# Expert rows returned through device memory, the second expert stage unrolled over four weight buffers, and the value products of attention put side by side

## The edit

In the attention loop all four value products of head s-1 are issued together behind the V projection; before, the first two alternated with the last two transposes.

In both expert stages a tile's result is copied from PSUM to `y_out` and stored in `tokens_at`, over the input rows of that tile. When all but the last one (stage one, `BACK[0]` = 10) or two (stage two, `BACK[1]` = 9) tiles are stored, GpSimd gathers the rows by token into `xn` with four indirect DMAs, and VectorE adds them to X. A token whose row is in a later tile reads a row of zeros and is served by `combine`, which runs only for these last tiles. The identity products that put X into the four banks are gone.

The second expert stage is written out for its 11 tiles. It has four weight buffers instead of two, alternates its gate and up banks, and issues `gate_up` of tile t ahead of `down` of tile t-1.

```diff
+        BACK = (TILES - 1, TILES - 2)
+        puts = [overlay(f"put{n}", at * 2 * KB, [P, T], F32R) for n, at in enumerate((40, 36))]
+        y_out = part(35, D)
...
+        NF = 4
+        wg = [part(at, KD, I1) for at in (17, 48, 0, 6)]
...
             # SyncE, first expert stage
+            def store_rows(l, t):
+                wait_in_loop(y_written[l], t + 2)
+                dst = tokens_at[l].rearrange("(t p) d -> t p d", p=P)
...
+                sp.dma_start(dst, y_out).then_inc(y_stored[l], 16)
             def tile_loads(t, e):
                 token_rows(0, t)
                 for q in range(4):
...
                     quarter_loads(e, q)
+                store_rows(0, t - 1)
...
             # SyncE, second expert stage
             for n in range(2):
-                sp.wait_ge(down_done, n + 1)
+                small_loads(n, n)
+            tiles3.wait_ready(sp, ("o4", B - 1))
+            for n in range(2, NF):
                 small_loads(n, n)
...
-            token_rows(1, 1)
-            with sp.Fori(1, E // 2) as i:
-                for n in range(2):
-                    token_rows(1, i * 2 + n)
-                    wait_in_loop(down_done, i * 2 + n + 1)
-                    small_loads(n, i * 2 + n)
...
+            for t in range(1, TILES + 1):
                 token_rows(1, t)
-                sp.wait_ge(down_done, t + 1)
-                small_loads(t % 2, ...)
+                if t >= 2 and t - 2 < BACK[1]:
+                    sp.wait_ge(down_done, t - 1)
...
+                    if t + 2 < TILES:
...
+                        small_loads((t + 2) % NF, e)
+                    store_rows(1, t - 2)
...
             # GpSimd
+            def rows_to_tokens(l):
+                pool.wait_ge(scattered[l], 16 * B)
+                pool.wait_ge(back_known[l], 1)
+                pool.wait_ge(y_stored[l], 16 + BACK[l] * 16)
+                for b in range(B):
+                    pool.indirect_dma_start(xn[:, b], None, tokens_at[l],
+                                            bass.IndirectOffsetOnAxis(ap=back_int[:, b:b + 1], axis=0))\
+                        .then_inc(rows_back[l], 16)
...
             # VectorE
+            def rows_out(l, t):
+                dve.wait_ge(y_stored[l], t * 16 + 16)
+                dve.tensor_copy(y_out, ps[:, 2]).then_inc(y_written[l], 1)
...
+            def add_rows(l):
+                dve.wait_ge(rows_back[l], 16 * B)
+                for b in range(B):
+                    ins = dve.tensor_tensor(X[:, b], X[:, b], xn[:, b], ALU.add)
+                last_step(ins)
...
             # TensorE, attention
                 if before:
-                    values(s - 1, (s - 1) % H, (s - 1) // 4, 0)
                     turn_probs(s - 1, 2)
-                    values(s - 1, (s - 1) % H, (s - 1) // 4, 1)
                     turn_probs(s - 1, 3)
...
                 if before:
-                    values(s - 1, (s - 1) % H, (s - 1) // 4, 2)
-                    values(s - 1, (s - 1) % H, (s - 1) // 4, 3)
+                    for q in range(4):
+                        values(s - 1, (s - 1) % H, (s - 1) // 4, q)
...
             # TensorE, first expert stage
             for b in range(B):
-                pe.matmul(ps[:, 4 + b], ident[:], X[:, b], start=True, stop=False)
-                pe.matmul(ps[:, 4 + b], onehotT[:, b * P:(b + 1) * P], b2, start=False, stop=True)
+                pe.matmul(ps[:, 4 + b], onehotT[:, b * P:(b + 1) * P], b2, start=True, stop=True)
...
-                    if q == 0:
-                        combine(0, t)
                     project(t, q)
-            combine(0, TILES)
+            combine(0, 0, False)
...
             # TensorE, second expert stage (before: gate and up, turn_tokens, combine, down)
+            for t in range(TILES):
+                gate_up(t)
+                if t + 1 < TILES:
+                    turn_tokens(1, t + 1)
+                if t >= 1:
+                    down(t - 1)
+            combine(1, 0, True)
+            down(TILES - 1)
+            combine(1, 1, False)
```

More of the change, by code:

```diff
@@ L229, in build @@
         pick = part(39, B, P)
-        put = overlay("put", 40 * 2 * KB, [P, T], F32R)
+        BACK = (TILES - 1, TILES - 2)
+        puts = [overlay(f"put{n}", at * 2 * KB, [P, T], F32R) for n, at in enumerate((40, 36))]
+        y_out = part(35, D)
         y_hi = overlay("y_hi", 41 * 2 * KB, [P, D], F32R)
@@ L237, in build @@
         zeros = overlay("zeros", 84 * KB, [P, D])
+        back_row = overlay("back_row", 182 * KB + 256, [P, 3, B])
+        back_int = overlay("back_int", 182 * KB + 384, [P, B], mybir.dt.int32)
         slot_int = overlay("slot_int", 182 * KB + 128, [P, B], mybir.dt.int32)
@@ L251, in build @@
         ident_r = overlay("ident_r", 179 * KB + 512, [P, P], F32R)
[L253 to L257, removed]
+        NF = 4
+        wg = [part(at, KD, I1) for at in (17, 48, 0, 6)]
+        wu = [part(at, KD, I1) for at in (19, 50, 2, 8)]
+        wd = [part(at, IB, D) for at in (21, 52, 4, 10)]
+        sgF = [part(at, IB, P)[:] for at in (25, 26)]
+        huF = [part(at, IB, P)[:] for at in (12, 13)]
         ps = ctx.enter_context(nc.psum_tensor("ps", [P, 8, 512], F32))
@@ L286, in build @@
         masks_made = sem("masks_made")
-        pool_step = sem("pool_step")
         q_ready = sem("q_ready")
@@ L338, in build @@
         put_ready = [sem("put_ready0"), sem("put_ready1")]
-        tile_step = [sem("tile_step0"), sem("tile_step1")]
         gathered = [sem("gathered0"), sem("gathered1")]
@@ L351, in build @@
         combined = [sem("combined0"), sem("combined1")]
-        x_copied = sem("x_copied")
-        out_copied = [sem("out_copied_act"), sem("out_copied_dve")]
+        y_stored = [sem("y_stored0"), sem("y_stored1")]
+        back_known = [sem("back_known0"), sem("back_known1")]
+        rows_back = [sem("rows_back0"), sem("rows_back1")]
+        x_added = sem("x_added")
         mask_rounded = sem("mask_rounded")
@@ L362, in build @@
         row0_written = sem("row0_written")
-        wF_loaded = [sem("wF_loaded0"), sem("wF_loaded1")]
+        wF_loaded = [sem(f"wF_loaded{n}") for n in range(NF)]
         choice_ready = sem("choice_ready")
@@ L555, in token_rows @@
                 sp.dma_start(rows_in, src).then_inc(rows_in_loaded[l], 16)
+            def store_rows(l, t):
+                wait_in_loop(y_written[l], t + 2)
+                dst = tokens_at[l].rearrange("(t p) d -> t p d", p=P)
+                dst = dst[t] if isinstance(t, int) else dst[bass.ds(t, 1)].rearrange("o p d -> (o p) d")
+                sp.dma_start(dst, y_out).then_inc(y_stored[l], 16)
             def tile_loads(t, e):
@@ L590, in _ @@
             tiles3.wait_read(sp, "slot_row")
-            token_rows(1, 1)
-            with sp.Fori(1, E // 2) as i:
-                for n in range(2):
-                    token_rows(1, i * 2 + n)
-                    wait_in_loop(down_done, i * 2 + n + 1)
-                    small_loads(n, i * 2 + n)
-            sp.wait_ge(experts_known[1], 1)
-            for t in range(E, TILES):
-                token_rows(1, t)
-                sp.wait_ge(down_done, t + 1)
-                small_loads(t % 2, sp.value_load(expert_int[0:1, t - E:t - E + 1], min_val=0, max_val=E - 1))
-            token_rows(1, TILES)
+            for t in range(1, TILES + 1):
+                token_rows(1, t)
+                if t >= 2 and t - 2 < BACK[1]:
+                    sp.wait_ge(down_done, t - 1)
+                    if t + 2 == E:
+                        sp.wait_ge(experts_known[1], 1)
+                    if t + 2 < TILES:
+                        e = t + 2 if t + 2 < E else sp.value_load(expert_int[0:1, t + 2 - E:t + 3 - E], min_val=0, max_val=E - 1)
+                        small_loads((t + 2) % NF, e)
+                    store_rows(1, t - 2)
             for b in range(B):
-                sp.wait_ge(out_copied[b % 2], b // 2 + 1)
+                sp.wait_ge(x_added, B + b + 1)
                 sp.dma_start(out[b], X[:, b]).then_inc(stored, 16)
@@ L705, in _ @@
             scatter_tokens(0)
+            rows_to_tokens(0)
             for st in ("3", "4"):
@@ L714, in _ @@
             scatter_tokens(1)
+            rows_to_tokens(1)
         @block.scalar
@@ L883, in _ @@
                 tile_tokens(0, t + 1)
-            act.wait_ge(combined[0], TILES + 1)
-            for b in range(B):
-                act.activation(X[:, b], ps[:, 4 + b], ACT.Copy).then_inc(x_copied, 1)
             def small_attention(st, norm, kbias, wait_w):
@@ L962, in gate @@
                 act.wait_ge(gu_tile, t * 2 + 1)
-                act.wait_ge(hu_ready, t + 1)
-                act.activation(sgF, ps[:, 0, 0:IB * P].rearrange("p (m s) -> p m s", m=IB), ACT.Sigmoid)\
+                if t >= 2:
+                    act.wait_ge(hu_ready, t - 1)
+                act.activation(sgF[t % 2], ps[:, 4 * (t % 2), 0:IB * P].rearrange("p (m s) -> p m s", m=IB), ACT.Sigmoid)\
```

(127 more changed lines are left out.)

## The computation

```python
# layer 0, first attention: x attends to ctx (4 x 2048 tokens), 16 heads of width 32
scores = einsum('bhqd,bhkd->bhqk', Q / sqrt(32), K)
attn = einsum('bhqk,bhkd->bhqd', stable_softmax(scores), V)
...
# layer 0, last stage: each token goes to one of 8 experts
#   hidden 2048 wide (w1, b1), back to 512 (w2, b2), added to the token
...
# layer 1, last stage: each token goes to one of 8 experts
#   h = silu(x @ w_gate.T) * (x @ w_up.T)      256 wide
#   y = h @ w_down.T                           512 wide, added to the token
```

## The kernel as it stood

| | |
|---|---|
| median of 3 runs | 1592.35 us (1587.66 to 1594.04) |
| the profiled execution, its own time | 1588.54 us |
| its span | 1586.8 us |
| TensorE busy | 1482.6 us, 93% of the span |
| VectorE / ScalarE / GpSimd busy | 782.0 / 604.9 / 208.6 us |
| DMA, mean over the span | 116 GB/s |
| chain of waits, share of TensorE | 88% |
| attention, 100 to 500 us | TensorE busy 400.00 of 400 us, DMA share 0.18 |
| first expert stage, 1190 to 1230 us | TensorE busy 40.00 of 40 us, DMA share 0.85, 331 GB/s |
| second expert stage, 1500 to 1587 us | TensorE busy 79.23 of 87 us, DMA share 0.56, 202 GB/s |

### One profiled run, no edit

One profiled execution on the slowest core, in us unless ns is written; L12 is line 12 of the kernel. 1 busy time (PEld: TensorE's weight loads), 2 busy tenths in 40 slices (PEclk: granted clock), 3 DMA queues, 4 the chain that ended last, 5 costly groups with the idle time before them and its releaser, 6 DMA issues.

```text
span 1586.8 us, 26045 instructions
## 1 busy us (share of the span) xinstructions
PE 1482.6 (93%) x10532; PEld 1113.1 (70%) x10532; DVE 782.0 (49%) x1244; ACT 604.9 (38%) x1098; POOL 208.6 (13%) x360
## 2 busy tenths in 40 slices
PE   7999999999999999988988889999999898877898
PEld 4877777777777777744457469999999645444686
DVE  5244554554455544453867235555655426355333
ACT  4244544454444544452434014444444225143011
POOL 4212321222121301100030010000000004022100
PEclk9999999999999999999998879999999899999799
DMA  5151311141103111051002516878888300200264
GB/s 227 31 210 54 107 28 25 25 133 28 26 23 107 28 28 25 24 213 61 1 0 109 210 34 266 320 303 319 321 308 330 149 0 1 80 1 1 86 232 165
DMA packets 43130, 184.00 MB, mean 116 GB/s; under 512 B 7576, under 2 KB 7704, under 8 KB 27680
## 3 DMA queue, kind: packets, MB, share of 16 engines
q1 hardware_dynamic: 42400, 180.62, 31.3%
q0 software_dynamic: 640, 2.10, 0.3%
HBM read 156.47 MB, written 9.44 MB: 105 GB/s over the span
## 4 chain that ended last, share of the span: by engine, by line
PE 88%; DVE 6%; ACT 2%; POOL 2%; issue 1%; DMA 1%; SPq 0%; DVEq 0%; ACTq 0%
PE ps L1553 10%; PE ps L1555 10%; PE ps L1554 10%; PE ps L1793 10%; PE ps L1596 9%; PE ps L1528 8%; PE ps L1520 7%; PE ps L1587 5%; PE ps L1607 5%; PE ps L1784 3%; PE ps L1934 2%; POOL arena L712 2%; PE ps L1512 1%; PE ps L1941 1%; DVE sums L1418 1%
## 5 line engine op out<-in xcount | busy, mean ns | idle before, releaser
L1072 DVE TENSOR_REDUCE negmax<-ps 128x1 f32<-128x1024 f32 x128 | 150.9, 1220 | 64.1 <-PE ps L1587 64.0
L1793 PEld LDWEIGHTS ps<-arena,w1q 128*128 128x128 f32 x1408 | 162.2, 192 | 3.3 <-issue 0.8
L1793 PE MATMUL ps<-arena,w1q 128*128 128x128 f32 x1408 | 162.6, 275 | 0.0
L1596 PEld LDWEIGHTS ps<-ident,probs 128*128 128x128 f32 x1024 | 108.3, 140 | 73.6 <-issue 73.2
L1080 DVE COPY probsT<-ps 128x512 f32<-128x512 f32 x128 | 87.8, 686 | 144.2 <-PE ps L1596 144.2
L1596 PE MATMUL ps<-ident,probs 128*128 128x128 f32 x1024 | 153.9, 283 | 0.1
L769 ACT ACTIVATE probs<-ps,negmax 128x1024 f32<-128x1024 f32 x128 | 141.5, 1111 | 25.6 <-PE ps L1596 25.5
L1553 PE MATMUL ps<-w_hi,ctx_hi 128*128 128x256 f32 x512 | 149.3, 292 | 0.8 <-ACT K_tile L757 0.8
L1555 PE MATMUL ps<-w_hi,ctx_lo 128*128 128x256 f32 x512 | 144.9, 283 | 0.0
L1554 PE MATMUL ps<-w_lo,ctx_hi 128*128 128x256 f32 x512 | 144.8, 283 | 0.0
L1366 DVE TENSOR_TENSOR w_lo<-arena,w_hi 128x2048 fp32r<-128x2048 f32 x44 | 100.8, 2290 | 75.0 <-ACT w_hi L877 75.0
(11 more groups left out here) (255 smaller groups left out, 2525.8 us busy)
## 6 DMA issues: line engine op xcount, KB each, us to landing
w1q<-in_w SPq DMA_DIRECT2D x44, 1026.0 KB, 5.6
arena<-in_w SPq DMA_DIRECT2D x44, 1024.0 KB, 7.7
ctx_raw<-in_ctxT SPq DMA_DIRECT2D x16, 1024.0 KB, 5.1
K_rows<-K_tile SPq DMA_DIRECT2D x256, 64.0 KB, 2.0
tokens_at<-zeros SPq DMA_DIRECT2D x24, 256.0 KB, 3.1
arena<-tokens_at SPq DMA_DIRECT2D x22, 256.0 KB, 4.3
arena<-in_wg SPq DMA_DIRECT2D x11, 512.0 KB, 3.9
arena<-in_wu SPq DMA_DIRECT2D x11, 512.0 KB, 4.8
```

The source lines that it names most:

```text
L1072: ins = dve.tensor_reduce(negmax[:, i % 2, 1 + c:2 + c], ps[:, 2 * c:2 * c + 2], AX.XY, ALU.max)
L1596: ins = pe.transpose(ps[:, 4 + q % 2, (c % 4) * P:(c % 4 + 1) * P], probs[:, c * P:(c + 1) * P], ident[:])
L1793: ins = pe.matmul(ps[:, q % 2, m * P:(m + 1) * P], w1q[q][:, k * FQ + m * P:k * FQ + (m + 1) * P], xg[:, k], start=(k == 0), stop=(k == KD ...
```

## Forecast, written ahead of the run

TensorE was taken to bound the kernel everywhere the change acts, until another queue becomes longer. Attention -22, first-stage combines -20, identity products -7, stage ends +3, second expert stage +12 make -34 us: 1558 us, range 1536 to 1578.

## Measured

Run time went down by 0.94%.

The changed kernel takes 1577.29 us (median of 6 runs), the kernel before 1592.09 us. The ratio is 0.9906, with a 95% interval of 0.9881 to 0.993: faster by about 15 us, where 34 us were forecast. The direction is the forecast one and the time lies just inside the upper end of the range of 1536 to 1578 us, but the larger part of the expected gain did not arrive. The profiled execution spans 1573.9 us, 12.9 us less than the one of before.

The account below looks back on a forecast made before the run.

Parts of the forecast that it names:

- Attention, -22 us by standing the value products together: Attention: two value quarters per head lose 0.15 us each standing alone; with the transposes 0.35 us, times 64 heads, -22 us.
- First expert stage, -20 us for 11 combines: First expert stage: 11 of 12 combines go, 1.85 us each, -20 us; loads must run about a tenth faster than 331 GB/s.
- Identity products, -7 us: Both expert stages: the identity products go, 3.4 us each, -7 us.
- +3 us at the stage ends: Ends of the two expert stages: VectorE alone adds the banks to X, +3 us.
- Second expert stage, +12 us: Second expert stage: period near 10 us, seven tiles lose 2.4 us each, four gain less than 2 each; +12 us with tail.
- The strongest way to the other side: Whole kernel: reordered values gain nothing, first stage stays at 27 us per tile, second's rows' wait 12 us per tile; about 1610 us.

## Looking back

### Why the prediction was wrong: one term out of five, and it was three times too small

**The main cause.** In the two traces the change gained 50 us ahead of the second expert stage and lost 37 us in it, a net of 13 (15 by the medians, 1592 to 1577), where 34 us were forecast. The loss comes from the order in which SyncE issues its transfers there: the 256 KB of rows that the next tile needs stand behind 1.5 MB of weights, which are for the tile after that one, and behind a 256 KB store. With the rows' read issued first, behind the same products and with the same bytes, the kernel took 1527.7 us, 47 to 50 us less. The seven tiles that load weights took 13.2 us each instead of 7.6 before the change, and 7.2 with the reads first; the rows landed 6.1 us after issue, against 3.3 before the change and 2.8 with the reads first.

Point by point:

- **Attention, -22 us by standing the value products together: right.** The trace of the changed kernel shows -24.1 us, and that edit alone took the kernel of before from 1589.6 to 1564.0 us (ratio 0.984). A value quarter between two groups of transposes held TensorE's queue for 0.36 us, a further one behind another for 0.21 us. The products are 32 columns wide and the transposes 128. The Trainium skill states, in "TensorEngine Tiling (Array Packing)", Key Properties, that a change of tiling mode drains the engine. The 0.15 us of each lone quarter agree with this; whether a drain is what costs them was not tested apart from the order.
- **First expert stage, -20 us for 11 combines, with the loads able to run a tenth faster: right.** A tile went from 27.6 to 25.8 us, and all DMA, with the stores added, from 317 to 345 GB/s between 1000 and 1150 us, with TensorE busy all the time. Eight products of the same size put back into each tile made it 27.6 us again and cost the kernel 18 us (22 by the ratios). No sign that the stores cost TensorE anything there.
- **Identity products, -7 us, and +3 us at the stage ends: right within a few us.** The first expert stage with its four identity products gained 23.8 us. The stretch behind it gained 1.8 us: the second set of identity products (3.4 us) left, and the end of the first stage grew by 1.8 us (from 5.7 to 7.5 us between the last combine and the next transposes). The end of the second stage lies in the term that follows.
- **Second expert stage, +12 us: the step that failed.** The mechanism was named: the next tile's rows issued behind the weights, behind the down products and the copy, into a single buffer. The size was not: the period was put "near 10 us", a loss of 2.4 us in each of seven tiles. Measured were 13.2 us, a loss of 5.6 us in each. One such period was 1.1 us of transposes and 3.4 of down products, both at the half clock, 1.9 us for four issues and 6.2 us until landing; over the seven tiles the issues took 1.9 to 2.8 us and the landing 6.0 to 7.1. At full speed the transposes and down products take 0.4 and 1.7 us, so of the 3.2 us missing from the forecast period some 2.3 are the clock by this sum and the rest is issue and landing; with the clock kept up by added products the period fell by 1.4 us, to 11.8. The stretch to the end grew by 36.8 us.
- **What was left out is the clock.** While TensorE idles 4.1 to 6.5 us for the rows, its granted clock falls: 0.91 in the last 2 us of one such wait, 0.50 in the 2 us behind it, 0.76 in the mean of a period. The down products behind the wait run at 1.2 instead of 2.4 GHz. They are what SyncE waits for before it issues the next rows, so the slow products lengthen the period. The idle time in it does not grow by them, as the gate and up products start when they end. With 20 useless products added in each of the seven waits the clock stayed at 1.00 from the second wait on, and the kernel took 1564.4 us instead of 1577.3. The Trainium skill describes this oscillation in "TensorE: Matmul & The Clock Gate", section HAM oscillation, for a kernel that waits for a DMA at each step and restarts slow each time; the trace agrees.
- **The strongest way to the other side (values that gain nothing, a first stage held at 27 us per tile by saturated queues, 12 us per tile in the second, 1610 us): wrong in two parts and right in the third.** The values gained, and the first stage never waited for its loads. But if its 12 us are read as the period of a tile in the second stage, that was nearer to the measured 13.2 than the forecast's own 10. It came about with a mean DMA share of 0.46 at 162 GB/s, not through a stage full of traffic: the same traffic ran at 294 GB/s once the order was turned. The queues were full only while the rows waited (up to 367 GB/s) and empty behind it. A queue can be half empty on average and still keep a small transfer behind a large one. The Trainium skill states in "DMA: Bandwidth & Descriptors", section Queues, rings and completion order, that each DMA engine consumes the descriptors of a ring in ring order; the landing times of the rows behind and ahead of the weights (6.1 and 2.8 us) agree.

### What to carry to other kernels

Ask of each transfer in one queue how soon it is needed, and issue the small and urgent one ahead of the large one that is early. Four weight buffers instead of two did not keep the loads out of the rows' way here; only the order of issue did. A mean DMA share hides this: look at the share inside the wait. When a forecast puts a wait of some microseconds in front of TensorE, count the products behind it at the half clock as well, above all if something on the loop waits for them. A change of several parts can hide a loss behind a gain: here one edit of attention (25 us) was worth more than all parts together (15 us).

### What the hardware showed that was not expected

- Useless work made the kernel faster: 140 added products in TensorE's waits took 11 to 13 us off.
- How long a wait slows TensorE is not the same each time. With the rows' read issued first, a wait of 2.11 us (at 1466.84) was followed by down products of 3.13 us, one of 2.09 us (at 1501.97) by down products of 1.88 us.
